# Layer norms of a two-layer decoder: scale and offset moved from VectorE to ScalarE

## The edit

The subtract-and-multiply of every layer norm leaves VectorE. ScalarE does it as `Identity(scale * x + bias)`, four activations of 128x128 with scale and bias per partition. GpSimd makes `bias = -mean * scale` beside the scale, so a norm has four GpSimd instructions where it had two. ScalarE's part stands in its queue at the same steps of `ORDER` as the old part in VectorE's queue. The small buffers for mean, variance and scale are now one set for each half.

```diff
--- before.py
+++ after.py
@@ -304,10 +304,10 @@
 
 
         stats = sb("stats", [P, B, 6])
-        mv = sb("mv", [P, B, 2])
+        mv_of = {half: sb(f"mv_{half}", [P, B, 2]) for half in "xy"}
         pause = sb("pause", [P, 1])
-        vare = sb("vare", [P, B])
-        rs = sb("rs", [P, B])
+        vare_of = {half: sb(f"vare_{half}", [P, 2, B]) for half in "xy"}
+        rs_of = {half: sb(f"rs_{half}", [P, 2, B]) for half in "xy"}
         power = sb("power", [P, 2, B])
 
 
@@ -371,8 +371,8 @@
         ln2_ready = signal("layer_norm2_ready", 3)
         var_ready = signal("variance_ready", 3)
         var2_ready = signal("variance2_ready", 3)
-        rs_ready = signal("inverse_deviation_ready", 6)
-        rs2_ready = signal("inverse_deviation2_ready", 6)
+        rs_ready = signal("inverse_deviation_ready", 9)
+        rs2_ready = signal("inverse_deviation2_ready", 9)
         gate_shifted = signal("gates_shifted", 1)
         gate_exp = signal("gates_exponentiated", 1)
         tab_ready = signal("tables_ready", B)
@@ -687,8 +687,19 @@
                 act.wait_ge(wr(name), product_done(g, name))
                 act.copy(dst, ap(name) if src is None else src).then_inc(em(name), 1)
 
+            def normalize(g, half, src, dst, ready, scaled, n):
+
+                rs = rs_of[half]
+                act.wait_ge(scaled.sem, scaled.at(g, 3 * n))
+                for b in range(B):
+                    m = act.activation(dst[:, b, :], src[:, b, :], ACT.Identity, bias=rs[:, 1, b:b + 1],
+                                       scale=rs[:, 0, b:b + 1])
+                m.then_inc(ready.sem, 1)
+
             def attention(g, s, i):
                 nk = (P, NKEY)[s - 1]
+                if i == LAST:
+                    normalize(g, "x", ys, xs, ln_ready, rs_ready, s)
                 if 2 <= i < NCHUNK + 2:
 
                     k = i - 2
@@ -749,8 +760,13 @@
                         act.wait_ge(wr(name), product_done(g, name))
                         act.activation(hT[:, e % 2, c, :], ap(name), ACT.Gelu).then_inc(em(name), 1)
 
+                elif step == "end":
+                    normalize(g, "x", ys, xs2, ln_ready, rs_ready, 3)
+
             def second(g, step):
-                if step in ("xT3", "xT4", "xT5"):
+                if step in ("norm4b", "norm5b", "out"):
+                    normalize(g, "y", ys2, xs2, ln2_ready, rs2_ready, {"norm4b": 1, "norm5b": 2, "out": 3}[step])
+                elif step in ("xT3", "xT4", "xT5"):
                     take(g, ("xT", int(step[2])), xT2[:, :])
                 elif step == "kv4":
                     for p in range(2):
@@ -826,11 +842,15 @@
                                            bias.rearrange("p (h e) -> p h e", e=E), ALU.add)
                 m.then_inc(vm_ready.sem, 1)
 
-            def inverse_deviation(g, var, done, n):
+            def inverse_deviation(g, half, var, done, n):
+                mv, vare, rs = mv_of[half], vare_of[half], rs_of[half]
                 pool.wait_ge(var.sem, var.at(g, n))
-                pool.tensor_tensor(vare[:, :], mv[:, :, 1], power[:, 1, :], ALU.add).then_inc(done.sem, 1)
-                pool.wait_ge(done.sem, done.at(g, 2 * n - 1))
-                pool.tensor_tensor(rs[:, :], vare[:, :], power[:, 0, :], ALU.pow).then_inc(done.sem, 1)
+                pool.tensor_tensor(vare[:, 1, :], zero64[:, 0:B], mv[:, :, 0], ALU.subtract)
+                pool.tensor_tensor(vare[:, 0, :], mv[:, :, 1], power[:, 1, :], ALU.add).then_inc(done.sem, 1)
+                pool.wait_ge(done.sem, done.at(g, 3 * n - 2))
+                pool.tensor_tensor(rs[:, 0, :], vare[:, 0, :], power[:, 0, :], ALU.pow).then_inc(done.sem, 1)
+                pool.wait_ge(done.sem, done.at(g, 3 * n - 1))
+                pool.tensor_tensor(rs[:, 1, :], vare[:, 1, :], rs[:, 0, :], ALU.mult).then_inc(done.sem, 1)
 
             def mask_keys(g, s, i):
 
@@ -873,13 +893,13 @@
                         pool.wait_ge(wr(("PV", s, b - 2)), product_done(g, ("PV", s, b - 2)))
                         values(g, s, b)
                     if i == LAST:
-                        inverse_deviation(g, var_ready, rs_ready, s)
+                        inverse_deviation(g, "x", var_ready, rs_ready, s)
                 elif step == "end":
-                    inverse_deviation(g, var_ready, rs_ready, 3)
+                    inverse_deviation(g, "x", var_ready, rs_ready, 3)
 
             def second(g, step):
                 if step in ("norm4b", "norm5b", "out"):
-                    inverse_deviation(g, var2_ready, rs2_ready, {"norm4b": 1, "norm5b": 2, "out": 3}[step])
+                    inverse_deviation(g, "y", var2_ready, rs2_ready, {"norm4b": 1, "norm5b": 2, "out": 3}[step])
                 elif step == "xT3":
                     pool.wait_ge(ln_ready.sem, ln_ready.at(g, 3))
                     residual(xb2, xs2, b4_o, xb2_ready)
@@ -945,16 +965,8 @@
                 link(g, m)
                 dve.memset(pause[:, :], 0.0)
                 for b in range(B):
-                    m = dve.bn_aggr(mv[:, b, :], stats[:, b, :])
+                    m = dve.bn_aggr(mv_of[half_now[0]][:, b, :], stats[:, b, :])
                 m.then_inc(done.sem, 1)
-
-            def normalize(g, src, dst, ready, scaled, n):
-
-                dve.wait_ge(scaled.sem, scaled.at(g, 2 * n))
-                for b in range(B):
-                    m = dve.tensor_scalar(dst[:, b, :], src[:, b, :], mv[:, b, 0:1], rs[:, b:b + 1],
-                                          ALU.subtract, ALU.mult)
-                m.then_inc(ready.sem, 1)
 
             def attention(g, s, i):
                 nk = (P, NKEY)[s - 1]
@@ -1000,7 +1012,6 @@
                        .then_inc(em(name), 1)
                     dve.wait_ge(em(("y", s, B - 1)), product_read(g, ("y", s, B - 1)))
                     moments(g, ys, var_ready, s)
-                    normalize(g, ys, xs, ln_ready, rs_ready, s)
 
             def gates(g):
 
@@ -1083,7 +1094,6 @@
                     dve.wait_ge(em(("expert", NE - 1)), product_read(g, ("expert", NE - 1)))
                     dve.wait_ge(stored.sem, stored.at(g, 0))
                     moments(g, ys, var_ready, 3)
-                    normalize(g, ys, xs2, ln_ready, rs_ready, 3)
                     assert links["x"] == CHAIN[0], links
 
             def residual(g, name, n):
@@ -1247,8 +1257,6 @@
                 elif step == "norm4":
                     residual(g, "y4", 1)
                     moments(g, ys2, var2_ready, 1)
-                elif step in ("norm4b", "norm5b"):
-                    normalize(g, ys2, xs2, ln2_ready, rs2_ready, int(step[4]) - 3)
                 elif step == "scale5":
                     dve.wait_ge(wr("q5"), product_done(g, "q5"))
                     heads = lambda t: t.rearrange("p (h e) -> p h e", e=E)
@@ -1285,7 +1293,6 @@
                     spikes(g, step[1])
                 elif step == "out":
                     moments(g, ys2, var2_ready, 3)
-                    normalize(g, ys2, xs2, ln2_ready, rs2_ready, 3)
                     assert links["y"] == CHAIN[1], links
 
             run(dve, first, second)
```

## The program it belongs to

```python
def _layernorm(x, axis=-1, eps=1e-05):
    m = jnp.mean(x, axis=axis, keepdims=True)
    v = jnp.var(x, axis=axis, keepdims=True)
    return (x - m) / jnp.sqrt(v + eps)

x = _layernorm(x + L0_attn(x))             # causal softmax attention, 16 heads of 8
x = _layernorm(x + L0_xattn(x, ctx, ctx))  # 77 context tokens
x = _layernorm(x + L0_ffn(x))              # 8 experts of 512, gelu, best 2 per token
x = _layernorm(x + L1_attn(x))             # linear attention, elu + 1
x = _layernorm(x + L1_xattn(ctx, ctx, x))  # 5 sampled context places per head
x = _layernorm(x + L1_ffn(x))              # relu squared, then 5 spiking steps
```

## The kernel as it stood

| | before |
|---|---|
| time, median of three | 1969.97 us |
| the profiled execution's own time | 1952.85 us |
| span of the profiled execution | 1951.0 us |
| TensorE busy (matmul) | 1589.1 us, 81% |
| VectorE busy | 1406.8 us, 72% |
| ScalarE busy | 668.6 us, 34% |
| GpSimd busy | 641.3 us, 33% |
| mean granted TensorE clock | 0.898 |
| `normalize` on VectorE | 192 instructions, median 341 ns |
| idle time of VectorE just before it, to the inverse deviation | 64.8 us in 41 waits |
| GpSimd's small addition in a norm | 48 instructions, 202 ns each |
| GpSimd's power in a norm | 48 instructions, median 1017 ns |
| TensorE's waits for the normalized tile | weight loads 53.6 us, matmuls 48.6 us (they overlap) |

### Its profile

The page is one execution under the profiler, slowest core; times in us unless marked ns, Lnnn a source line. Parts: engine busy times, 40 slices in busy tenths (PEclk is TensorE's granted clock), DMA queues, the critical chain, the costliest instruction groups (busy, mean ns, idle before and its releaser), DMA issues. The chain is left out here.

```text
span 1951.0 us, 38505 instructions
## 1 busy us (share of the span) xinstructions
PE 1589.1 (81%) x15488; PEld 1231.8 (63%) x15488; DVE 1406.8 (72%) x3223; ACT 668.6 (34%) x1367; POOL 641.3 (33%) x914
## 2 busy tenths in 40 slices
PE   6779877997879979798798987899787987879353
PEld 4656667666666657676585666766576765767242
DVE  4534878678786778767786687867878677876585
ACT  4433422434233433334333343243423343333100
POOL 7301633034420544106431164304442063410031
PEclk9889978999789978899898998899878997989756
DMA  6000021000310012000220002100031001200040
GB/s 201 1 1 1 1 79 61 1 15 1 96 44 1 15 34 88 18 1 15 61 78 1 15 1 88 52 1 15 15 90 35 1 15 36 86 18 7 0 138 6
DMA packets 27558, 69.94 MB, mean 36 GB/s; under 512 B 3160, under 2 KB 14456, under 8 KB 27000
## 3 DMA queue, kind: packets, MB, share of 16 engines
q1 hardware_dynamic: 27384, 67.49, 11.3%
HBM read 64.73 MB, written 2.75 MB: 35 GB/s over the span
## 5 line engine op out<-in xcount | busy, mean ns | idle before, releaser
L459 PE MATMUL ps<-KM,qT 128*128 128x308 f32 (+1 forms) x512 | 244.0, 569 | 64.3 <-DVE Pq L977 37.2
L459 PE MATMUL ps<-pt,VM 96*128 96x128 f32 (+1 forms) x2048 | 290.5, 290 | 4.1 <-issue 4.1
L459 PEld LDWEIGHTS ps<-pt,VM 96*128 96x128 f32 (+1 forms) x2048 | 268.2, 205 | 7.6 <-issue 5.5
L894 POOL TENSOR_TENSOR scratch<-scratch 128x160 f32<-128x160 f32 x256 | 144.5, 578 | 383.0 <-DVE scratch L1175 382.2
L831 POOL TENSOR_TENSOR vare<-mv,power 128x4 f32<-128x4 f32 x48 | 9.7, 202 | 775.8 <-DVE mv L948 775.8
L459 PE MATMUL ps<-xT,w_fc 128*128 128x512 f32 x512 | 241.9, 611 | 25.2 <-ACT hT L750 25.2
L459 PEld LDWEIGHTS ps<-w_proj,hT 128*128 128x128 f32 x2048 | 235.9, 192 | 16.3 <-issue 16.3
L699 ACT ACTIVATE Pq<-Pq 128x512 f32<-128x512 f32 (+1 forms) x256 | 140.1, 547 | 304.3 <-POOL Pq L868 159.5
L459 PEld LDWEIGHTS ps<-tab,hit 80*128 80x128 bf16 x7680 | 215.0, 98 | 39.8 <-DVE hit L1268 22.5
L459 PE MATMUL ps<-tab,hit 80*128 80x32 bf16 x7680 | 216.6, 180 | 27.6 <-DVE hit L1268 20.3
L459 PE MATMUL ps<-w_proj,hT 128*128 128x128 f32 x2048 | 237.8, 275 | 0.0
(11 more groups left out here) (158 smaller groups left out, 2156.4 us busy)
## 6 DMA issues: line engine op xcount, KB each, us to landing
hit<-u_rows SPq DMA_DIRECT2D x128, 400.0 KB, 3.5
xin<-in_x_dram SPq DMA_DIRECT2D x8, 256.0 KB, 3.0
w_fc<-in_L_ffn_fc_w_dram SPq DMA_DIRECT2D x1, 2048.0 KB, 17.6
out_dram<-xs SPq DMA_DIRECT2D x16, 128.0 KB, 1.8
late<-in_late_dram SPq DMA_DIRECT2D x1, 1453.0 KB, 11.1
ctxin<-in_ctx_dram SPq DMA_DIRECT2D x8, 154.0 KB
hT<-in_mask_BxS_if_dram SPq DMA_DIRECT2D x1, 1232.0 KB, 13.0
bias<-in_c_bias_dram SPq DMA_DIRECT2D x1, 1024.0 KB, 8.0
```

The source lines that it names most:

```text
L459: return pe.matmul(o, lhsT, rhs, start=start, stop=stop)
L894: pool.tensor_tensor(kvs[:, h % HH, 2 * p:2 * p + 2, :, :].rearrange("q b n e -> q (b n) e"), gwt[:, k % 4, :, :, 0, :].rearrange("q b n e ...
```

## Measured

New time over old: 1.0597, so slower.

The changed kernel takes 2085.14 us, the median of four runs (2084.52 to 2091.26), beside 1969.62 us for the kernel before (1965.65 to 1971.04). The ratio is 1.0597, 95% interval 1.0572 to 1.0622: 115.5 us slower. That is the direction forecast, and just above the range of 2020 to 2085.

What follows compares the result with a forecast made beforehand. TensorE was taken to bound the mixture steps and the hand-offs around it the rest. Seven passes of stalls and longer norms add 85 us, with relief and clock cost about cancelling: about 2052 us, +4%, range 2020 to 2085.

Steps and rivals of the forecast that it cites:

- The stall ahead of the last expert: At `out`, ScalarE waits for the norm ahead of the last expert's Gelu and TensorE, with two banks, stops: +5.2 us.
- The stall at the start of a pass: At `end`, ScalarE waits for the norm before emptying the next pass's first transposes: +5 us.
- The clock after the stalls: TensorE's clock after longer idle stretches may cost as much as VectorE's relief gives back, perhaps 15 us.
- seven passes have all of it: 7 x (5.2 + 5 + 2): Sum over seven passes of the waits at `out` and `end` and the longer norms after both attentions: 85 us.
- The longer norms after the attentions: The norms after both attentions, on which TensorE waits, get about 1 us longer each.
- VectorE's relief: In the attention steps, work and waits taken off VectorE give back perhaps 15 us.
- The rival: VectorE binds the attention steps, nearly all 130 us count, queues absorb ScalarE's stalls: about 1945 us; chance of faster 0.04.

## Review

### Why the prediction was right in direction and too small

**The main cause of the measured outcome is ScalarE's in-order queue.** The norm's activations wait for VectorE's moments and GpSimd's scale, and the instructions queued behind them were ready, or soon would be, and TensorE needed them. With nothing but that wait added to the kernel before, VectorE still doing the norms, the time went from 1970.06 to 2058.02 us, 88 of the 115.5 us. In the changed kernel, moving one of the six norms of a group behind four Gelus took the time from 2085.14 to 2037.60 us. With GpSimd's two further instructions alone added to the kernel before it stayed at 1963.03 us. The Trainium skill, page "PSUM — Partial Sum Buffer", section "Engine vs sequencer instructions", says that the queues of ScalarE, VectorE and GpSimd are strictly first in, first out; the trace agrees: ScalarE was idle for 7.19 us ahead of a norm, and the Gelu behind it began 5.97 us after TensorE had begun its product, where in the kernel before it was 1.06 us.

**The stall ahead of the last expert: right, mis-sized.** Seven passes hold work of both layers. At the last norm of the second layer, ScalarE holds back the Gelu that empties TensorE's two banks. I forecast 5.2 us a pass; it was 6.6. The idle time of TensorE was 4.71 us. The rest is that it came back at the lower clock: over that stretch its busy time for the same matmuls rose from 9.81 to 11.67 us and the mean granted clock fell from 1.00 to 0.90.

**The stall at the start of a pass: right, near in size.** At the first layer's last norm, ScalarE holds back the copy of the next group's transposed input. I forecast 5 us; the stretch grew by 6.8 us and about 1 us came back right behind it, 5.8 net. Again part of it is the clock, 0.72 in that stretch where it was 1.00: four matmuls of 128x512 took 3.55 us where they had taken 1.96.

**The clock after the stalls.** The forecast allowed it 15 us for the whole kernel. TensorE's busy time for the same matmuls grew by 1.9 and 1.6 us a pass at these two places and by 1.1 us at the next one, which makes about 32 us in seven passes, an estimate from the views of one pass.

**The norm inside the first attention: missed.** The step that failed is "seven passes have all of it: 7 x (5.2 + 5 + 2)". It has no term for the second layer's first norm, which stands in ScalarE's queue among the exponentials of the first layer's attention, and gives no reason for leaving it out. The exponential behind the norm had its input at 728.83 us, but GpSimd made the norm's scale and offset only after that, until 730.52, and the four activations ran first; the exponential started at 732.10, and TensorE was idle for 4.12 us where it had been idle for 0.95. That is 3.2 us a pass, 22.6 us in all. With waits alone it was 25.0 us; with GpSimd's extra instructions alone 2.9 us. The second layer's second norm, ahead of a Gelu early in the mixture, has no term either and cost 0.95 us a pass, 6.6 us (9.2 us with waits alone, 0.0 with GpSimd's instructions alone).

**The longer norms after the attentions: right for one, not shown for the other.** I forecast 1 us a pass for each, 14 us for the two. The one after the second attention cost 10.5 us over the seven passes, against 0.0 with waits alone and 3.0 with GpSimd's instructions alone. Around the one after the first attention the changed kernel stands 6.7 us above the kernel with waits alone, but the kernel with GpSimd's instructions alone, whose norm is shorter, stands 0.9 us higher still. So that difference is not shown to be the norm's.

**VectorE's relief: wrong.** I forecast that some 15 us would come back in the attention steps. The second attention did run 12.0 us quicker than in the trace before, but it did so by 11.8 us with waits alone and by 12.0 us with GpSimd's offset alone, and in both of these VectorE does every norm. So that gain is not the relief. The instructions taken off VectorE were 75.1 us of its busy time, 452 ns each on the mean; the 66 us of the forecast took their median. What could be relief is 2.4 us at the norm inside the first attention (22.6 against 25.0 us with waits alone) and 2.3 us in the mixture (7.0 against 9.3 us), and no run separates it there from the other differences between these two kernels.

**The rival** that I put at 1945 us, in which VectorE binds the attention steps and the stalls of ScalarE are absorbed, failed on both halves: the two stalls cost 46.0 and 40.3 us in seven passes, and the attention steps gained at most 2.4 us that kernels with VectorE's norms did not gain too.

Together: 33 us too little. The terms as written add up to 1970 + 85 = 2055 us, as relief and clock cancel; 2052 was put down. Against the forecast of 36.4 and 35 us, the two stalls are 9.6 and 5.3 us larger, which is the 15 us that the clock was allowed. What is left to explain the error are the two norms without a term, 22.6 and 6.6 us, and the relief of 15 us that did not come. That is more than 33 us, as these terms come from traces: the profiled execution of the kernel before took 1952.85 us, some 17 us under its median, and its second attention was 12 us slower than in four of the five other kernels. They don't add up to the microsecond.

### What to carry to other kernels

Before work is moved to an idle engine, walk down that engine's queue at each place where it lands and ask what stands behind it, whether that was ready earlier than the new operands, and who needs it. ScalarE was 34% busy and still the wrong place, because the cost was its waiting time; where the work has to go there, put it behind the instructions that free other engines, as one step's move did for 47.5 us. And count every place: the two left out of the sum cost 29 us.

### What the runs showed of the hardware

Idle stretches of TensorE cost more than their length here. At the start of a pass the idle time ahead of the first projections went from 0.88 to 6.04 us, 5.2 us more, and the stretch grew by 6.8: behind it four 128x512 matmuls took 3.55 us where the kernel before needed 1.96 us, and the mean granted clock of the stretch was 0.72 instead of 1.00.

The granted clock can also differ between kernels where nothing near by was changed. The first half of the second attention takes 43.1 or 47.0 us for the same work, at a mean clock of 0.92 or 0.80, and one kernel had the slow form in all seven passes while another, which differs from it only some 80 us earlier in each pass, had the quick form in all. The mean clock alone does not tell the length: with waits alone the same stretch took 43.0 us at 0.88 in five of seven passes. What picks the form was not settled; it moves this kernel by up to 26.5 us, more than many changes are worth.
